# Causal masks moved off TensorE: GpSimd selections in two strip attentions, a fused mask-and-minimum in big attention

## The edit

In differential and splat the `future` times `eye` matmuls go; the scores of the diagonal blocks go through the exponential unmasked, and GpSimd zeroes the future half of each diagonal block of `pT` (four heads, 128 x 128 each) before the value products, which wait for it on the new counter `cleared`. `V_LAG` grows by one slot there, differential's `scale_outputs` is split in two calls some slots apart, and splat's GpSimd feature work is cut in four parts, with its start slots shifted. In splat the first map's products use all 32 rows, with a second copy of the query strip in which ScalarE zeroes the feature rows (`plain_strip`). In big attention the mask matmul goes: the queries are scaled by a negative number, and one VectorE operation adds a mask held in SBUF, writes the masked scores to SBUF and takes their minimum; ScalarE's exponential reads them from there with scale -1. Rope keeps its mask products.

```diff
@@ -315,11 +315,13 @@
     nc = c.nc
-    scale = float(1.0 / np.sqrt(np.float32(DH0)))
+    scale = -float(1.0 / np.sqrt(np.float32(DH0)))
     pairs = H0 // 2
     wo_loaded = [c.counter(f"big_wo_loaded{p}", 16) for p in range(2)]
+    late_filled = c.counter("big_late_filled", 1)
+    late_ready = c.counter("big_late_ready", 1)
     bo_loaded = c.counter("big_bo_loaded", 16)
@@ -349,6 +351,9 @@
         oT = c.sb("big_oT", [P, 2, T], ctx=ctx)
+        late = c.sb("big_late", [P, T], ctx=ctx)
+        filled_mark = c.sb("big_filled_mark", [P, 2, NT], ctx=ctx)
+        masked = c.sb("big_masked", [P, 2, T], ctx=ctx)
         neg_max = c.sb("big_neg_max", [P, 2, NT], ctx=ctx)
@@ -407,9 +412,7 @@
                 nc.tensor.matmul(c.bank[:, bank, 0:width], qT[:, slot, i * P:width], kT[:, slot, 0:width],
-                                 start=True, stop=False)
-                nc.tensor.matmul(c.bank[:, bank, i * P:width], c.ident_bf[:, :], c.causal[:, :],
-                                 start=False, stop=True).then_inc(s_filled.sem, 1)
+                                 start=True, stop=True).then_inc(s_filled.sem, 1)
@@ -523,8 +526,8 @@
                 width = (i + 1) * P
-                nc.scalar.activation(probs[:, i, 0:width], c.bank[:, S0 + i % 2, 0:width], ACT.Exp,
-                                     bias=neg_max[:, slot, i:i + 1],
+                nc.scalar.activation(probs[:, i, 0:width], masked[:, i % 2, 0:width], ACT.Exp,
+                                     bias=neg_max[:, slot, i:i + 1], scale=-1.0,
                                      accum_out=total[:, slot, i:i + 1]).then_inc(exp_done.sem, 1)
@@ -571,8 +574,10 @@
                 dve.wait_ge(s_filled.sem, s_filled.at(u, i + 1))
-                nc.vector.tensor_reduce(neg_max[:, slot, i:i + 1], c.bank[:, S0 + i % 2, 0:(i + 1) * P],
-                                        axis=AX.X, op=ALU.max, negate=True).then_inc(max_ready.sem, 1)
+                width = (i + 1) * P
+                nc.vector.memset(filled_mark[:, slot, i:i + 1], 0.0)
+                nc.vector.tensor_tensor_reduce(masked[:, i % 2, 0:width], c.bank[:, S0 + i % 2, 0:width], late[:, T - width:T],
+                                               1.0, 3e38, ALU.add, ALU.min, neg_max[:, slot, i:i + 1]).then_inc(max_ready.sem, 1)
@@ -640,11 +645,16 @@
             dve.sem_inc(v_ready.sem, 2)
+            dve.wait_ge(late_ready.sem, late_ready.at(0, 1))
             each_unit(dve, start, unit, end)
             pool.sem_inc(head_added.sem, 2)
+            nc.gpsimd.memset(late[:, :], 0.0).then_inc(late_filled.sem, 1)
+            pool.wait_ge(late_filled.sem, late_filled.at(0, 1))
+            nc.gpsimd.affine_select(out=late[:, T - P:T], in_=late[:, T - P:T], compare_op=ALU.is_ge, fill=-MASKED,
+                                    base=0, pattern=[[-1, P]], channel_multiplier=1).then_inc(late_ready.sem, 1)
             norm.pool(pool, 0)
...
@@ -1408,7 +1419,8 @@
     E_LAG = span + 6
-    V_LAG = LANES + E_LAG + 1
+    selected = kind != "rope"
+    V_LAG = LANES + E_LAG + (2 if selected else 1)
     V_GAP = 1
@@ -1418,10 +1430,10 @@
     MOMENTS, NORMED, FIRST_T, PROJECT = {"rope": (-44, -42, -38, -34), "differential": (-60, -57, -52, -48),
-                                         "splat": (-92, -89, -84, -80)}[kind]
+                                         "splat": (-90, -87, -82, -78)}[kind]
     FED_MOMENTS, FED_NORMED, FED_T, FED_Y = (MOMENTS - at for at in ((19, 16, 11, 7) if kind == "splat" else (18, 15, 10, 6)))
     START = FED_MOMENTS if fed else MOMENTS
-    ARGUED, BENT = -64, -40
+    ARGUED, BENT = -62, -40
     SUMMED_LAG = 4
...
@@ -1550,6 +1563,8 @@
         if kind == "splat":
+            plain_strip = sb("plain_strip", [P, 3, T])
+            plain_rows = sb("plain_rows", [P, 1])
             tops = sb("tops", [P, 2, NT, HG, 2])
...
@@ -1750,9 +1774,9 @@
-            def strip_rows(j, m):
-
-                return slice(STRIP * j, STRIP * j + (DH1 if kind == "splat" and not m else STRIP))
+            def queries_of(m, s):
+
+                return plain_strip[:, s % 3, :] if kind == "splat" and not m else strip["q"][:, s % strip["q"].shape[1], :]
@@ -1762,10 +1786,10 @@
                     after(pe, max_ready, lane - len(S_BANKS) + 1)
-                rows = strip_rows(j, m)
+                rows = slice(STRIP * j, STRIP * (j + 1))
                 s = b * NG + g
                 bank = c.bank[:, S_BANKS[lane % len(S_BANKS)], :]
-                queries = strip["q"][:, s % strip["q"].shape[1], :]
+                queries = queries_of(m, s)
                 keys = strip["k2" if m and kind == "differential" else "k"][:, s % 3, :]
@@ -1783,7 +1807,7 @@
                 bank = c.bank[:, E_BANKS[lane % len(E_BANKS)], :]
-                for i, at in KEY_LANES[lane_kind]:
+                for i, at in () if selected else KEY_LANES[lane_kind]:
                     for part in range(NT):
@@ -1792,13 +1816,13 @@
                         nc.tensor.matmul(bank[:, at:at + T - i * P], minus[rows, m, :], queries[rows, i * P:T],
-                                         start=False, stop=False, skip_group_check=True)
-                    queries = strip["q"][:, s % 3, :]
+                                         start=(at == 0), stop=False, skip_group_check=True)
+                    queries = queries_of(m, s)
                 keys = strip["k2" if m and kind == "differential" else "k"][:, s % 3, :]
-                rows = strip_rows(j, m)
                 for i, at in KEY_LANES[lane_kind]:
                     last = nc.tensor.matmul(bank[:, at:at + T - i * P], keys[rows, i * P:(i + 1) * P],
-                                            queries[rows, i * P:T], start=False, stop=True, skip_group_check=True)
+                                            queries[rows, i * P:T], start=(kind == "differential" and at == 0), stop=True,
+                                            skip_group_check=True)
                 last.then_inc(e_filled.sem, 1)
@@ -1806,6 +1830,8 @@
                 for i in tiles:
+                    if selected:
+                        after(pe, cleared, NT * u + i + 1)
                     for j in range(HG):
@@ -1835,7 +1861,8 @@
                     wait_drained(pe, *plan[n - 2][1:])
-                    after(pe, exp_done, LANES * (u + 1))
+                    if not selected:
+                        after(pe, exp_done, LANES * (u + 1))
                     values(m_bank(n), *divmod(u, per_batch), range(1))
@@ -1861,6 +1888,10 @@
                     last = nc.scalar.copy(target[:, s % target.shape[1], :], bank)
+                    if kind == "splat" and what == "q strip":
+                        if s == 0:
+                            after(act, minus_made, 2)
+                        last = nc.scalar.activation(plain_strip[:, s % 3, :], bank, ACT.Copy, scale=plain_rows[:, 0:1])
                 elif what == "values":
@@ -2005,6 +2036,7 @@
                 link(nc.vector.tensor_reduce(picked[:, :, :], here, axis=AX.X, op=ALU.max))
+                link(nc.vector.tensor_reduce(plain_rows[:, :], picked[:, 0, :], axis=AX.X, op=ALU.max))
                 for m in range(2):
@@ -2209,7 +2241,7 @@
-            def scale_outputs(s):
+            def square_outputs(s):
@@ -2217,11 +2249,23 @@
                 link(nc.gpsimd.tensor_tensor(out, out, by_tile(gain), ALU.mult))
+
+            def scale_outputs(s):
+
+                b, g = divmod(s, NG)
+                out = attn[:, b % 2, :, g * HG * DH1:(g + 1) * HG * DH1].rearrange("p t (h d) -> p t h d", d=DH1)
                 after(pool, sums_of_squares, s + 1)
                 nc.gpsimd.tensor_tensor(out, out, scale, ALU.mult).then_inc(group_done.sem, 1)
+
+            def clear_future(u, tile, lanes_done):
+
+                after(pool, exp_done, u * LANES + lanes_done)
+                block = pT[:, u % 2, :, KEY_AT[tile]:KEY_AT[tile] + P]
+                nc.gpsimd.affine_select(out=block, in_=block, compare_op=ALU.is_ge, fill=0.0, base=0,
+                                        pattern=[[0, HG], [1, P]], channel_multiplier=-1).then_inc(cleared.sem, 1)
@@ -2250,15 +2294,27 @@
                         norm.pool(pool, turn_of(b, False))
-                    if kind == "splat" and b and slot == batch_slot(b) + ARGUED:
-                        arguments(pool, nc.gpsimd, link, b)
-                    if kind == "splat" and b and slot == batch_slot(b) + BENT + 1:
-                        make_features(pool, nc.gpsimd, link, b)
+                    for part in range(4):
+                        if kind == "splat" and b and slot == batch_slot(b) + ARGUED + 2 * part:
+                            arguments(pool, nc.gpsimd, link, b, part)
+                        if kind == "splat" and b and slot == batch_slot(b) + BENT + 1 + 2 * part:
+                            make_features(pool, nc.gpsimd, link, b, part)
+                u, at = divmod(slot - E_LAG, LANES)
+                if selected and 0 <= u < units and at == 4:
```

(42 more changed lines are left out.)

## The computation

```python
# big: 16 heads of 128
logits = einsum('bthd,bThd->bhtT', q, k) * rsqrt(128)
weights = softmax(logits - 1e10 * (1 - (i >= j)))

# differential: 16 heads, two maps of depth 8 each
probs = softmax(q @ k.T * 8**-0.5 + causal)            # 32 maps
aw = probs[:, :, 0] - lam * probs[:, :, 1]
attn = aw @ v                                          # then RMS norm, gain, Wo

# splat: 16 heads of depth 16, two maps
std_out = out_proj(softmax(where(mask, scores, neg)))
splat_attn = (amp * qg) @ kg.T + strength * (amp * qg * qd) @ (kg * kd).T   # 8 + 8 features per head
gsa_out = out_proj(softmax(where(mask, scores + sensitivity * splat_attn, neg)))
x = x + (1 - blend) * std_out + blend * gsa_out
```

## The kernel as it stood

| what | value |
|---|---|
| median of 3 runs | 3735.81 us (3734.43 to 3746.81) |
| the profiled execution: its time, its span | 3743.37 us, 3741.7 us |
| TensorE matmul busy | 3553.9 us (95%), 23550 instructions |
| VectorE busy | 1748.4 us (47%) |
| ScalarE busy | 1090.5 us (29%) |
| GpSimd busy | 258.4 us (7%), 311 instructions |

### Profiler output for the unedited kernel

One profiled execution on the slowest core, in us unless ns is written; L12 is line 12 of the kernel. 1 busy time (PEld: TensorE's weight loads), 2 busy tenths in 40 slices (PEclk: granted clock), 3 DMA queues, 4 the chain that ended last, 5 costly groups with the idle time before them and its releaser, 6 DMA issues. The chain is left out here.

```text
span 3741.7 us, 59202 instructions
## 1 busy us (share of the span) xinstructions
PE 3553.9 (95%) x23550; PEld 2146.0 (57%) x23550; DVE 1748.4 (47%) x5751; ACT 1090.5 (29%) x2235; POOL 258.4 (7%) x311
## 2 busy tenths in 40 slices
PE   8999999997999998799999988999989998899998
PEld 5666666664656565466566654444446665444444
DVE  4454544444556462555454523333336554333333
ACT  2333333331345353144444431000003443100000
POOL 0000000001021121011010010000000000000000
PEclk9999999997899997789897879999998998999999
DMA  2111111110000000000000010122210001112221
GB/s 70 44 43 46 45 44 44 46 44 18 1 2 2 2 2 1 23 1 2 1 2 1 2 55 11 32 45 32 33 21 1 2 2 55 11 32 45 32 33 31
DMA packets 32865, 89.64 MB, mean 24 GB/s; under 512 B 6005, under 2 KB 9717, under 8 KB 30329
## 3 DMA queue, kind: packets, MB, share of 16 engines
q1 hardware_dynamic: 29160, 76.38, 8.8%
q0 software_dynamic: 3472, 9.97, 0.9%
HBM read 67.33 MB, written 2.10 MB: 19 GB/s over the span
## 5 line engine op out<-in xcount | busy, mean ns | idle before, releaser
L2117 DVE CUSTOM_DVE_ANT_0 splat_added<-bank,strip_mask 128x384 f32<-128x384 f32 (+3 forms) x512 | 231.3, 488 | 237.9 <-PE bank L1771 236.4
L2117 DVE CUSTOM_DVE_ANT_0 differential_added<-bank,strip_mask 128x384 f32<-128x384 f32 (+3 forms) x512 | 231.9, 487 | 154.6 <-PE bank L1771 148.3
L1771 PE MATMUL bank<-splat_k_strip,splat_q_strip 32*128 32x128 f32 (+7 forms) x1024 | 296.4, 522 | 6.6 <-DVE splat_tops L2117 6.6
L1800 PE MATMUL bank<-splat_q_strip,splat_k_strip 16*128 16x512 f32 (+7 forms) x1024 | 293.4, 492 | 0.0
L1771 PE MATMUL bank<-differential_k_strip,differential_q_strip 32*128 32x512 f32 (+3 forms) x1024 | 268.0, 492 | 11.5 <-DVE differential_q_rows L2117 10.7
L1800 PE MATMUL bank<-differential_top_strip,differential_k_strip 32*128 32x512 f32 (+3 forms) x1024 | 272.8, 481 | 0.0
L587 DVE COPY big_pT<-bank 128x128 f32<-128x128 f32 (+3 forms) x256 | 125.5, 490 | 311.3 <-PE bank L420 310.2
L1876 ACT ACTIVATE splat_pT<-bank 128x512 f32<-128x512 f32 (+1 forms) x384 | 189.6, 524 | 250.1 <-PE bank L1800 247.9
L1789 PE MATMUL bank<-strip_eye,strip_future 32*128 32x32 bf16 x5120 | 255.6, 175 | 0.8 <-ACT differential_pT L1876 0.2
L2641 ACT ACTIVATE moe_silu<-bank 128x512 f32<-128x512 f32 x64 | 38.2, 597 | 739.0 <-PE bank L2536 739.0
L397 PE MATMUL bank<-x_normed_T,big_w 128*128 128x512 f32 x512 | 246.1, 604 | 0.7 <-ACT x_normed_T L241 0.7
(11 more groups left out here) (379 smaller groups left out, 6499.9 us busy)
## 6 DMA issues: line engine op xcount, KB each, us to landing
big_w<-in_big_w SPq DMA_DIRECT2D x64, 449.0 KB, 3.2
moe_w<-in_moe_w SPq DMA_DIRECT2D x16, 1248.0 KB, 5.4
moe_rep<-moe_softT SPq DMA_DIRECT2D x128, 128.0 KB
big_wo<-in_big_wo POOLq DMA_DIRECT2D x64, 128.0 KB, 2.3
moe_sw<-in_moe_shared SPq DMA_DIRECT2D x2, 1088.0 KB, 5.2
out<-x_resid SPq DMA_DIRECT2D x1, 2048.0 KB, 7.5
x_resid<-in_x POOLq DMA_DIRECT2D x1, 1536.0 KB, 8.2
x_resid<-in_x SPq DMA_DIRECT2D x1, 512.0 KB, 3.9
```

Source lines behind the costliest of these rows:

```text
L1771: last = nc.tensor.matmul(bank[:, at:at + (i + 1) * P], queries[rows, i * P:(i + 1) * P], keys[rows, 0:(i + 1) * P], start=True, stop=True)
L1800: last = nc.tensor.matmul(bank[:, at:at + T - i * P], keys[rows, i * P:(i + 1) * P], queries[rows, i * P:T], start=False, stop=True, skip_ ...
L2117: last = nc.vector.tensor_tensor_reduce(scratch, bank[:, at:at + width], mask[:, T - width:T], 1.0, -3e38, ALU.add, ALU.max, top)
```

## A guess before measuring

TensorE was taken to set the pace in differential and splat (busy 195.7 and 198.2 of 200 us). 3736 - 125 (mask products) - 25 (big attention) + 10 (new waits) gave about 3595 us, range 3480 to 3690.

## On the chip

Change in run time: -3.0%.

The changed kernel takes 3630.14 us (median of 4, 3626.86 to 3637.93), the kernel before 3741.31 us beside it: a ratio of 0.9701, 95% interval 0.9666 to 0.9736, 111 us less. The profiled execution has a span of 3636.3 us against 3741.7.

What follows compares the result with a forecast made beforehand.

Steps and rivals of the forecast that it cites:

- Zeroed rows change no column count: nothing.: In splat's first map, using 32 rows with zeroed ones was claimed to cost or save no time.
- mask products, 125 us for 4096: In differential and splat, removing 2048 mask products of 32 columns from each stage was to save 125 us.
- bounds of 82 and 199: For differential and splat's 4096 mask products: 199 us at 49 ns each, 82 us at 20 ns with burst tails hidden.
- 20 ns step of a burst: In differential and splat, each further mask product in a burst was to cost about 20 ns; one alone lasts 174 ns.
- Big attention, 25 us: In big attention, removing 256 mask products was to save 25 us, bounded at 56 us; VectorE is half idle for the fused pass.
- GpSimd, 10 us of new waits: In differential and splat, selections between a unit's last exponential and its value products were allowed 10 us of new waits.
- 1.4 us had been scaled from a two-input operation: On GpSimd, a 512-element selection was to last about 1.4 us, from 725 ns for 256 elements.
- The way to the other side: Selections of 3 us or more delay 64 units' value products, 190 us, ending about 3775 us; chance of slower 0.08.
- 49 ns busy each: In differential and splat, mask products priced by busy time, 18.5 us for 380, giving 199 us for 4096.

## Review

### Why the prediction was right, and two of its terms were not

- **Outcome.** Forecast 3595 us, 3480 to 3690, faster at 0.88; measured 3630.14 us, 111 us less where 141 had been forecast. The time and the direction were right, but two large terms were off in opposite directions and nearly made up for each other: that the sum came out this near is luck.
- **Main cause.** Two causes of like size, and a smaller one. The zeroed rows, with which splat's first map uses 32 rows in place of 16, raised the granted clock in splat from 0.86 to 0.97: with the 16-row products put back the ratio is 0.9842 instead of 0.9701, 53 us. The mask products are gone from TensorE: with them put back in both stages it is 0.9823, 46 us. Big attention's change alone has 0.9942, 22 us. These are more than 111 us together because the first two are each taken as the last step. Taken as the first step behind big attention's change, the zeroed rows are worth 45 us (0.9942 to 0.9823) and the mask products 37 us (0.9942 to 0.9842); in either order the three add up to 112 or 113 us. The intervals of these ratios are 0.3 to 0.7% wide on each side, 10 to 27 us, so which of the two is larger isn't shown.
- **The step that failed: "Zeroed rows change no column count: nothing."** The forecast priced a product by its columns alone. Measured, the zeroed rows bring splat's granted clock from 0.86 to 0.97, and splat's stretch from its first to its last row maximum from 586 to 533 us. In differential, leaving out 16 rows in which the keys are zeros lengthened the same stretch from 492 to 546 us, as its clock fell from 0.94 to 0.83. The profile before had shown the sign: a clock of 0.87 over 200 us of splat in which TensorE was busy 198 us. A low clock under a busy TensorE, in a stage whose products use fewer rows than its neighbour's, should have been counted as something that the change could give back.
- **The trace against a page.** The section "HAM oscillation — how this bites in real kernels" of the Trainium skill's page "TensorE: Matmul & The Clock Gate" ties the clock's fall back to the lower level to waits between groups of matmuls. Here, with differential's first map on 16 rows, it fell to 0.50 with TensorE busy 20.00 of 20 us by the profile, so waits alone don't explain it; the measurement decides.
- **The term that was mis-sized: mask products, 125 us for 4096, from bounds of 82 and 199.** At equal clock they cost 22 us in each stage's stretch of maxima, and 46 us in the whole kernel by the ratios: 11 to 14 ns each, according to what is counted. Both bounds were too high: not even the 20 ns step of a burst, read from busy time, is what the stage pays. In the trace of the kernel before they run beside the score products:

```profile
1626.60 0.58 PE L1771 MATMUL bank<-splat_k_strip,splat_q_strip 32*128 32x384 f32 x1
1626.62 0.26 PE L1789 MATMUL bank<-strip_eye,strip_future 32*128 32x32 bf16 x4
1626.71 0.58 PE L1771 MATMUL bank<-splat_k_strip,splat_q_strip 32*128 32x384 f32 x1
```

Four mask products (L1789) start between two score products that are 0.11 us apart, while the first still runs. That this overlap is why they are cheap is likely, but was only argued: no run took it away. Nor is the price the same everywhere: in splat on 16 rows the stretch took 587 us with the mask products (big attention's change alone) and 586 us without, on 32 rows 555 and 533 us. Each is one profile, so that they cost nothing at the low clock is a hint and not shown.

- **Big attention, 25 us: right.** 20 us by the traces (differential's first maximum at 899.2 instead of 919.3 us), 22 by the run. The fused pass with its memset and its read of the accumulator is 134 ns longer than the reduction, and ScalarE's exponential from SBUF takes 722 instead of 687 ns; VectorE (49.8 of 100 us busy) and ScalarE (33.9) had the idle time for both.
- **GpSimd, 10 us of new waits: 0.9 us of matmuls, 6.9 us of weight loads.** A selection takes 641 ns where 1.4 us had been scaled from a two-input operation. In differential the matmuls of the value products waited for one once, 0.9 us; the loads of their weights waited 3.9 us there and 3.0 us in splat. The way to the other side (selections of 3 us, 190 us of waits) was far off.
- **A second page that the trace bears out.** The Trainium skill's "GPSIMD Engine Reference", section "4.1 Engine selection", says that one-input operations on GpSimd run at about line rate and two-input ones at about half of VectorE's pace. Here the one-input selection took 1.25 ns an element (641 over 512) and the two-input sum from which the forecast scaled 2.8 (725 over 256), twice VectorE's 1.35 (691 ns for 512 elements of a two-input operation in big attention): the scaling used the wrong kind of row.
- **Open.** Whether the products of the scores or of the shifted scores matter more to the clock, and how many rows are enough, wasn't tried. Products over 16 rows are also not all that goes with a low clock: at the end of differential in the kernel before, when only shifted scores, masks, value products and a few transposes were left, none of them over fewer than 32 rows, the clock was 0.50 with TensorE busy 19.79 of 20 us. The cause there wasn't looked for.

```profile
1440.00:1460.00 20.00, 19.79 (x138) 9.91 (x141) 1.34 (x4) 6.85 (x14) 5.75 (x6) 0.50 0.00 1
```

### What to carry to other kernels

Look at the granted clock of a stage beside its busy share: where TensorE is busy all the time and the clock is below 1.00, there may be time to be had that no count of instructions shows. Widening splat's products to 32 rows with rows of zeros in the queries, at no cost in columns, brought back 53 us here, and narrowing differential's products to 16 rows lost 54 us in that stage. Price small matmuls that run beside others by putting them back at equal clock, not by their busy time: 49 ns busy each were 11 to 14 ns of time. And where two effects meet in one stage, undo each with the other kept and with the other undone: the two prices can differ.

### What the runs showed of the hardware that was not expected

- Products over 16 rows of a row group of 32, in half of differential's maps, went with a clock that fell to the lower level while TensorE was busy 20.00 of 20 us: 0.50 to 0.75 in the pieces of 20 us from 1000 to 1080 us. With the same products over 32 rows, the keys zeros in the added ones, the pieces had 1.00 from 1000 to 1060 us and 0.87 in the last, with a mean of 0.99 from 1200 to 1400 us.
- With 16 rows in splat and no mask products the time varied from 3659.7 to 3712.84 us in four runs, against 3626.86 to 3637.93 us with 32 rows. The kernel before, with 16 rows and the mask products, varied only from 3744.76 to 3757.83 us in eight, so the rows alone don't explain it.
- A 512-element selection on GpSimd took 641 ns, less than its two-input sum of 256 elements at 725 ns.
